# Down products of a mixture of experts: one product of 512 columns for two of 256, and a second addition on VectorE

**Profile.** One profiled execution on the slowest core, in us unless ns is written; L12 is line 12 of the kernel. 1 busy time (PEld: TensorE's weight loads), 2 busy tenths in 40 slices (PEclk: granted clock), 3 DMA queues, 4 the chain that ended last, 5 costly groups with the idle time before them and its releaser, 6 DMA issues.

```text
span 387.4 us, 8414 instructions
## 1 busy us (share of the span) xinstructions
PE 359.8 (93%) x3388; PEld 305.7 (79%) x3388; DVE 253.4 (65%) x486; ACT 148.7 (38%) x262; POOL 209.9 (54%) x196
## 2 busy tenths in 40 slices
PE   5979868679979999999999999999999999999996
PEld 3858755456757878898888888888888888888886
DVE  0459459998999895686755475474556556465564
ACT  1114255423664351634344244334334334333221
POOL 1547816978674263829556356546626644652321
PEclk9989999986999999999999999999999999999999
DMA  6920203003101006013022112103210000000012
GB/s 199 350 85 27 83 33 83 4 3 86 55 18 41 2 2 217 3 55 89 21 67 72 29 33 76 56 2 82 54 30 0 3 0 1 2 0 3 0 41 70
DMA packets 11383, 20.07 MB, mean 52 GB/s; under 512 B 1392, under 2 KB 3664, under 8 KB 11344
## 3 DMA queue, kind: packets, MB, share of 16 engines
q1 hardware_dynamic: 11344, 19.52, 16.8%
HBM read 18.47 MB, written 1.05 MB: 50 GB/s over the span
## 4 chain that ended last, share of the span: by engine, by line
PE 74%; DVE 12%; POOL 6%; issue 5%; ACT 1%; DMA 1%; SPq 0%; DVEq 0%; ACTq 0%; POOLq 0%
PE bank L432 9%; PE bank L433 8%; PE bank L434 8%; PE scores L432 6%; PE scores L433 6%; PE scores L434 6%; PE bank L465 5%; PE bank L467 5%; PE bank L466 5%; PE bank L513 5%; PE scores L466 3%; PE scores L465 3%; PE scores L467 3%; POOL wlo L781 2%; DVE h L885 1%
## 5 line engine op out<-in xcount | busy, mean ns | idle before, releaser
L791 POOL TENSOR_TENSOR halves<-first,halves 128x512 fp32r<-128x512 f32 x63 | 83.2, 1324 | 114.7 <-ACT halves L722 99.7
L716 ACT ACTIVATE first<-first 128x512 f32<-128x512 f32 x64 | 40.4, 632 | 133.9 <-DVE first L957 133.9
L432 PE MATMUL bank<-xh,whi 128*128 128x512 f32 x160 | 64.0, 400 | 2.3 <-DVE first L957 1.6
L781 POOL TENSOR_TENSOR wlo<-raw,whi 128x512 fp32r<-128x512 f32 x48 | 63.1, 1323 | 1.8 <-ACT whi L701 1.8
L957 DVE TENSOR_SCALAR first<-bank,bias 128x512 f32<-128x512 f32 x40 | 30.0, 749 | 51.2 <-PE bank L434 51.1
L433 PE MATMUL bank<-xl,whi 128*128 128x512 f32 x160 | 62.7, 392 | 0.0
L434 PE MATMUL bank<-xh,wlo 128*128 128x512 f32 x160 | 62.4, 390 | 0.0
L722 ACT CAST halves<-first 128x512 fp32r<-128x512 f32 x64 | 39.5, 619 | 24.8 <-DVE first L970 13.0
L970 DVE SCALAR_TENSOR_TENSOR first<-first 128x512 f32<-128x512 f32 x64 | 47.0, 734 | 1.0 <-issue 0.4
L465 PE MATMUL bank<-whi,halves 128*128 128x256 f32 x152 | 43.2, 284 | 0.6 <-POOL halves L791 0.6
L467 PE MATMUL bank<-whi,halves 128*128 128x256 f32 x152 | 43.0, 283 | 0.0
(11 more groups left out here) (142 smaller groups left out, 727.2 us busy)
## 6 DMA issues: line engine op xcount, KB each, us to landing
raw<-in_wffn SPq DMA_DIRECT2D x40, 256.0 KB, 2.7
raw<-in_x SPq DMA_DIRECT2D x7, 384.0 KB, 6.2
raw<-in_wffn SPq DMA_DIRECT2D x8, 260.0 KB, 2.7
out<-h SPq DMA_DIRECT2D x8, 128.0 KB, 2.0
second<-in_wtok SPq DMA_DIRECT2D x3, 256.0 KB, 4.5
raw<-in_wqkv SPq DMA_DIRECT2D x1, 768.0 KB, 8.2
raw<-in_x SPq DMA_DIRECT2D x3, 128.0 KB, 2.6
wo<-in_wo SPq DMA_DIRECT2D x1, 256.0 KB, 6.3
```

The costliest lines, as they stand in the source:

```text
L432: nc.tensor.matmul(dst, wh, xhi, start=first, stop=False)
L716: nc.scalar.activation(swish[:, at % 2], gate[:, at % 2], ACT.Silu, scale=ALPHA)\
L781: nc.gpsimd.tensor_tensor(wlo[e % 2][:, cols], source_of(e, k), whi[e % 2][:, cols].bitcast(F32), ALU.subtract).then_inc(wlo_ready, 1)
L791: nc.gpsimd.tensor_tensor(al[:, at % 4], act[:, at % 2], ah[:, at % 4].bitcast(F32), ALU.subtract).then_inc(al_ready, 1)
```

**Timings so far.**

| | before |
|---|---|
| median of three runs | 387.47 us (386.82 to 388.44) |
| profiled execution, its own time | 389.17 us |
| profiled span | 387.4 us |
| TensorE (PE) busy | 359.8 us, 93%, 3388 products |
| VectorE (DVE) busy | 253.4 us, 65%, 486 instructions |
| GpSimd (POOL) busy | 209.9 us, 54% |
| ScalarE (ACT) busy | 148.7 us, 38% |
| granted TensorE clock, mean | 0.982 |
| chain that ended last | PE 74%, DVE 12%, POOL 6%, issue 5% |

**Computes.**

```python
gate_up = einsum('nd,ejd->nej', x, gate_up_proj) + gate_up_proj_bias   # 8 experts, 2 x 512
gate, up = split(gate_up, 2, axis=-1)
gate = minimum(gate, 7.0)
up = clip(up, -7.0, 7.0)
act = (up + 1.0) * gate * sigmoid(1.702 * gate)
out = einsum('nei,edi->ned', act, down_proj) + down_proj_bias          # 512 -> 256
y = einsum('ned,ne->nd', out, combine)     # softmax weight of the 4 best experts, 0 for the others
h = h + y
```

**Modification.** In all sixteen units, the two products of the activation's high part (by the weights' high part and by their low part) become one product of 512 columns. The high and low weights lie in one tensor now, so that one operand can cover both. Its two halves land in the two halves of a PSUM bank, and the third product still accumulates in the first half. VectorE adds both halves to `h`, one after the other, with a wait for the first addition between them. In a tile's last step the order is changed so that the wide product closes the sum.

```diff
+DOUBLE = range(EXPERTS * 2)
...
-        y_ps = [banks[2][:, 0:D], banks[3][:, 0:D], scores[:, 2, 0:D], scores[:, 3, 0:D]]
+        y_ps = [banks[2][:], banks[3][:], scores[:, 2, :], scores[:, 3, :]]
...
-        whi = [sb(f"whi{i}", [P, WCOLS], F32R) for i in range(2)]
-        wlo = [sb(f"wlo{i}", [P, WCOLS], F32R) for i in range(2)]
+        weights = sb("weights", [P, 2, 2, WCOLS], F32R)
+        whi, wlo = ([weights[:, i, part] for i in range(2)] for part in range(2))
...
             def weighted(u, i, m, p):
                 e, cols = unit_of(p)[0], slice(i * P, (i + 1) * P)
-                y = y_of(u, i)
+                y = y_of(u, i)[:, 0:D]
                 high, low = (w[e % 2][:, GU + m * D:GU + (m + 1) * D] for w in (whi, wlo))
+                if u in DOUBLE:
+                    two = y_of(u, i).rearrange("p (s n) -> p s n", s=2)
+                    pair = weights[:, e % 2, :, GU + m * D:GU + (m + 1) * D]
+                    if m < IC - 1:
+                        nc.tensor.matmul(two, ah[:, m, cols], pair, start=m == 0, stop=False)
+                        return nc.tensor.matmul(y, al[:, m, cols], high, start=False, stop=False)
+                    nc.tensor.matmul(y, al[:, m, cols], high, start=False, stop=False)
+                    return nc.tensor.matmul(two, ah[:, m, cols], pair, start=False, stop=True)
                 nc.tensor.matmul(y, ah[:, m, cols], high, start=m == 0, stop=False)
                 nc.tensor.matmul(y, ah[:, m, cols], low, start=False, stop=False)
                 return nc.tensor.matmul(y, al[:, m, cols], high, start=False, stop=m == IC - 1)
...
                     dve.wait_ge(down_done, after_tile(u, i))
-                    nc.vector.scalar_tensor_tensor(out=h[:, t], in0=y_of(u, i), scalar=ex[:, t, e:e + 1],
+                    y = y_of(u, i)
+                    if u in DOUBLE:
+                        link(nc.vector.scalar_tensor_tensor(out=h[:, t], in0=y[:, D:2 * D], scalar=ex[:, t, e:e + 1],
+                                                            in1=h[:, t], op0=ALU.mult, op1=ALU.add))
+                    nc.vector.scalar_tensor_tensor(out=h[:, t], in0=y[:, 0:D], scalar=ex[:, t, e:e + 1],
                                                    in1=h[:, t], op0=ALU.mult, op1=ALU.add).then_inc(y_added, 1)
```

**Outcome.** The kernel now needs 0.69% more time.

| | before | after |
|---|---|---|
| median | 387.38 us (386.82 to 388.44, 4 runs) | 389.82 us (388.84 to 391.02, 4 runs) |
| ratio | | 1.0069, 95% interval 1.0038 to 1.0100 |
| profiled execution, its own time | 389.17 us | 388.84 us |
| profiled span | 387.4 us | 387.1 us |
| TensorE busy | 359.8 us, 3388 products | 358.4 us, 3132 products |

The kernel became slower by 0.7%. (A fourth run of the kernel before brought its median to 387.38 us.) The two profiled spans are nearly equal all the same, and this must not be read as "no change": the profiled execution of before took 389.17 us against a median of 387.38, that of after was the shortest of its four. The first down product starts at 123.73 us in the one and at 120.41 in the other, although nothing before it in the program's order was changed.

A forecast was written before the change was run, and what follows sets the result against it. The prediction took TensorE to bound the kernel where the change acts, with VectorE also nearly full from 128 to 145 us. Its sum was 387.5 - 2.4 + 2.0 + 0.7 = 387.8 us, range 386.0 to 390.0.

The forecast's parts named there:

- One wide product is 0.0095 us cheaper than two narrow ones, 2.4 us in all: TensorE, all 256 groups: each group of three products falls from 0.357 to 0.348 us, saving 2.4 us, nearly all on the path.
- In the steady stretch the second additions are hidden: Steady stretch, 180 to 385 us: VectorE, busy 120.36 of 205 us, has room for about 28 us more, hiding the additions.
- The end loses 2.0 us, by the longer additions behind the last product: Program end: the last four tiles' additions take 3.7 instead of 1.7 us after the first is ready, 2.0 us lost.
- Around 128 to 145 us the crowded VectorE costs 0.7 us: Crowded stretch: three pairs add 1.5 us to a full VectorE, gate and up single-buffered; about 0.7 us reaches TensorE.
- Slower by 0.3 us in sum, most likely within 0.5%: Whole kernel: 387.5 to 387.8 us; chance 0.72 within 0.5%, 0.10 faster and 0.18 slower by more than that.
- The way named as the strongest to the other side: First sixteen steps: longer pairs delay gate and up 0.3 us at twelve early tiles, about 390.7 us; slower over 0.5%: 0.18.

**Why the prediction missed.**

The main cause of the slower time is the end of the program. The additions that the change puts on VectorE are exposed there: with the change in the last two units alone the kernel took 390.9 us against 386.9, a ratio of 1.0096 (1.0066 to 1.0126), and in the trace the stretch from the last gate products to the end grew from 12.25 to 15.05 us. The first three units, which are interleaved with attention, lose another 1.7 us. Both together outweigh the 1.6 us that the wide products save in between.

In the terms of the prediction, which were a gain of 2.4 us, a loss of 2.0 at the end and one of 0.7 in the crowded start, the traces give a gain of 2.1 and losses of 3.1 and 2.1 us (each loss counted before what its own wide products save). Both losses were too small in the prediction, the early one by more, 1.4 against 1.1 us; at the end a whole path was missing.

- **One wide product is 0.0095 us cheaper than two narrow ones, 2.4 us in all. Right in kind, a little too large.** The rows that this was read from give 2 x 0.119 - 0.229 = 0.009 us, which makes 2.3 us. In the steady part (from the third tile of unit 3 to the last step's gate products) 190 groups of products (48 steps of four tiles, less two) became 1.57 us shorter, 8.3 ns each instead of 9.5; times 256 that is 2.1 us. With the change in units 3 to 13 alone the kernel took 385.2 us against 386.9. What is saved is the part of a product's spacing that doesn't grow with columns. The Trainium skill, in "TensorE: Matmul & The Clock Gate", section "Back-to-back issue gap", gives N / 2.4 + 2.5 ns between starts for an isolated product of N columns on the warm clock (2.4 GHz), about 216 ns for 512 columns. The rows here, a stream of products at a granted clock of 1.00, show 229 ns. By the Trainium skill's figure a group would save 2.5 ns, 0.6 us in 256 groups, an estimate. The measured 8.3 ns decides.
- **In the steady stretch the second additions are hidden. Right.** TensorE's busy time is 180.00 of 180 us from 190 to 370 both before and after, though VectorE's rose from 105.16 to 137.50 us.
- **The end loses 2.0 us, by the longer additions behind the last product. This step failed: the path ahead of the last products was left out.** The term that was named came to 1.4 us. Its working was sound: with the change in the last unit alone, the additions took 3.7 us instead of 1.7. But the end of the span followed the last addition after 2.1 instead of 2.75 us, and the first addition came 0.06 us earlier in the last step. Before, the last addition ended at 384.65 us:

```profile
383.78 0.87 DVE L950 SCALAR_TENSOR_TENSOR h<-scores,ex,h 128x256 f32<-128x256 f32 x2
```

What was missed lies earlier. The additions of the unit before the last come ahead of the last gate operation in VectorE's order, and the activation of step 62, the last step but one, queues behind them, through ScalarE and GpSimd, until TensorE waits for its low part. With the change in that one unit alone TensorE waited 1.24 us, the stretch from the last gate products to the end grew by 1.36 us, and the kernel took 388.8 us against 387.2, a ratio of 1.0052 (1.0020 to 1.0083). In the kernel before, this wait did not exist, but there was no slack either:

```profile
378.90 1.84 POOL L791 TENSOR_TENSOR halves<-first,halves 128x512 fp32r<-128x512 f32 x1 [2.88 <-ACT halves L722]
```

GpSimd's low part ended at 380.74 us and the product that needs it started at 380.79. A view of waits shows nothing of a margin of 0.05 us. Elsewhere three steps lie between an activation and its down product; in the last step the next products are down products alone, and the distance shrinks. With the whole change but the activation put ahead of those additions, the wait vanished from the trace and the stretch to the end became 1.1 us shorter; the time of that kernel, 389.8 us against 386.9, could not confirm it.

- **Around 128 to 145 us the crowded VectorE costs 0.7 us. This step failed in size: the first three units lose 2.1 us, 1.7 after what they save.** The term was right for its place. From the first down product to the transposes of the last token tiles (`x2T`, the experts' input) it is 13.75 us before (to 137.48) and 14.39 after (to 134.80), +0.64, with a wait of 0.53 us for VectorE's gate operation. But the first three units share two accumulators in turn, and the third tile of unit 2 needs the accumulator of its first tile back. That costs as much again:

```profile
166.28 0.28 PE L465 MATMUL bank<-whi,halves 128*128 128x256 f32 x1
...
169.71 0.36 PE L465 MATMUL bank<-whi,halves 128*128 128x256 f32 x1
```

```profile
163.77 0.39 PE L471 MATMUL bank<-weights,halves 128*128 128x512 f32 x1
...
168.00 0.47 PE L471 MATMUL bank<-weights,halves 128*128 128x512 f32 x1 [0.81 <-DVE h L964]
```

Shown are unit 2's first tile and its third, before and then after: 3.43 against 4.23 us, 0.8 us more, the wait for the second addition of the first tile. Before, there was a thin margin here too: VectorE's addition of that tile ended at 169.55 us, 0.16 us before the third tile began.

```profile
169.07 0.48 DVE L950 SCALAR_TENSOR_TENSOR h<-bank,ex,h 128x256 f32<-128x256 f32 x1
```

The rest of the 1.7 us is 0.2 us of smaller delays. In one of them, at 160.90 us after, an up product starts 0.06 us after VectorE has freed its buffer, and the 24 gate and up products around it take 5.70 instead of 5.47 us. With the change in the first three units alone the kernel took 388.9 us against 386.9 and the interleaved stretch grew by 1.7 us, although its 48 groups of products save some 0.4 us.

- **Slower by 0.3 us in sum, most likely within 0.5%. The direction held, the size did not:** +3.0 us by the parts of the trace, +2.4 by the medians. That the measured 389.8 us still lies within the stated range, which ended at 390.0, and that the direction held, is no merit of the working, since 2.4 us of loss were not in it. The way named as the strongest to the other side, gate and up held up by 0.3 us at each of the twelve early tiles, isn't what happened either: one gate wait of 0.5 us and a delay of 0.2 us appear, and the largest early loss is of another kind.

**What to carry to other kernels.**

Work moved from the bottleneck to an idle engine is free only where that engine has slack at that moment; look for it at the ends and in the crowded start, stage by stage, and change only the stages in between. With units 3 to 13 alone changed, this kernel became 0.5% faster (385.2 us against 386.9) instead of 0.7% slower. Where a wait row is missing, take the difference between the time a result was ready and the time it was used: a margin of 0.05 or 0.16 us is a wait for the first instruction that is added ahead of it. And go one stage further back than the last instruction: what stands ahead of the last activation counts as much as what stands behind the last product.

**What the runs showed of the hardware.**

VectorE's busy time grew by 39.7 us, but 64 additions of 0.48 us are only 31. What else grew is the activation product, which reads and writes SBUF alone: its mean over 64 went from 0.734 to 0.942 us, 13 us in all, while gate and up operations, which read PSUM, kept 0.75. (Two operations of attention became 2.5 us shorter in sum, and part of the busy times overlaps, so 31 and 13 don't add up to 39.7.) It is longer when it meets a GpSimd operation. In the trace after, the 31 activation products that met none took 0.68 us each, the 33 that met one 0.68 to 1.80 us, 1.19 on average. First VectorE, then GpSimd, in the timelines after:

```profile
278.87 0.99 DVE L984 SCALAR_TENSOR_TENSOR first<-first 128x512 f32<-128x512 f32 x1
283.02 0.68 DVE L984 SCALAR_TENSOR_TENSOR first<-first 128x512 f32<-128x512 f32 x1
```

```profile
278.03 1.29 POOL L801 TENSOR_TENSOR halves<-first,halves 128x512 fp32r<-128x512 f32 x1 [3.02 <-ACT halves L732]
279.27 1.74 POOL L791 TENSOR_TENSOR weights<-raw,weights 128x512 fp32r<-128x512 f32 x1
280.98 1.28 POOL L801 TENSOR_TENSOR halves<-first,halves 128x512 fp32r<-128x512 f32 x1
```

The one of 0.99 us overlaps with two subtractions of GpSimd, of which the first ended at 279.32 us; that of 0.68 us found GpSimd idle. The second subtraction, 1.74 us, was itself longer than the 1.37 that its kind takes on average. The Trainium skill, in "GPSIMD Engine Reference", section "Specifications", says that GpSimd's SBUF interfaces are shared with VectorE and that they contend when a VectorE instruction has two SBUF inputs. This trace agrees: the activation product has two, the additions to `h`, with one input from PSUM, stayed at 0.48 us. The overlap comes with the additions and not with the new layout: between 185 and 372 us the mean of 45 activation products is 0.70 us before, 0.70 with only the first three or only the last two units changed, and 0.97 with units 3 to 13 changed. It costs nothing in the steady part, where TensorE never waits.

The start varies by up to 3.3 us between executions: the first down product began between 120.41 and 123.73 us in the eight traces of this study, in no evident relation to the edit. So the small terms here are settled by parts of a trace, and the times only bound them.
